# Gate logits from column groups of the array, and other work put at other places, in a fused attention and mixture-of-experts kernel

## The edit

- The four gate products of a tile now have the gate's weights as the stationary operand, widened from 8 to 32 columns (24 of them zeros), and write four separate groups of 32 partitions. ScalarE copies them to SBUF, and one more product with a matrix of ones and zeros (`pick`) adds the groups up and turns the logits back to rows.
- In the attention VectorE makes five pieces of low weights (two before), ScalarE six more of high weights; the target ahead of the first slot tile is ten low pieces (eight before).
- Row statistics have a buffer for each tile and two are made in the first round of the loop; the first choice takes five tiles instead of six.
- TensorE multiplies low rows by high weights ahead of high rows by low weights, except in the first slot tile. It runs 20 idle products in the routing instead of 14, 5 instead of 7 at the start, and one before each group of the placing products but the first.
- The load of Wq goes through ScalarE's queue, GpSimd looks at the branch for shared rows before it waits for the rows to add, and SyncE waits for the last scatters itself.

```diff
-        w_centred = sb("w_centred", [P, NCH, E])
+        w_centred = sb("w_centred", [P, NCH, GW])
+        pick = sb("pick", [P, E])
+        parts = sb("parts", [P, 2, P])
...
-        CHOICES = ((0, NT - 2), (NT - 2, NT))
+        CHOICES = ((0, NT - 3), (NT - 3, NT))
 
         HI_START, HI_WAIT, HI_ROUTE, HI_EACH = 2, 2, 20, 2
-        LO_EARLY, LO_EACH = 8, 3
-
-
-        START_IDLE, PLACE_IDLE, VALS_IDLE, CHOICE_IDLE, ROUTE_IDLE, GATHER_IDLE, TURN_IDLE = 9, 1, 7, 6, 14, 14, 2
+        HI_TILES = range(1, NT - 1)
+        LO_BODIES = range(2, NT - 1)
+        LO_EARLY, LO_EACH = 10, 3
+
+
+        START_IDLE, PLACE_IDLE, VALS_IDLE, CHOICE_IDLE, ROUTE_IDLE, GATHER_IDLE, TURN_IDLE = 9, 1, 5, 6, 20, 14, 2
...
+        def logits_bank(t):
+            return energy[:, 1, :] if t == NT - 1 else kv_bank if t == NT - 2 else small_bank
+
+        def parts_of(t):
+            return logits_bank(t)[:, P:2 * P]
...
-            sp.dma_start(w_small[:, 0, 0, :], Wq).then_inc(qk_loaded, 16)
...
-            sp.wait_ge(all_scattered, 1)
+            sp.wait_ge(n_used_done, 1)
+            used = sp.value_load(n_used[0:1, 0:1], min_val=MIN_TILES, max_val=SLOT_TILES)
+            for j in range(MIN_TILES - NG, MIN_TILES):
+                sp.wait_ge(scattered[j % NG], 16 * (j // NG + 1))
+
+            def landed_from(j):
+                with sp.If(used > j):
+                    sp.wait_ge(scattered[j % NG], 16 * (j // NG + 1))
+                    if j + 1 < SLOT_TILES:
+                        landed_from(j + 1)
+
+            landed_from(MIN_TILES)
...
-                if t + 3 < NT:
-                    root1(t + 3)
+                for i in range(3 if t == 0 else t + 4, min(t + 5, NT)):
+                    root1(i)
...
-                pool.wait_ge(y_sb, j + 1)
                 if j >= 2:
 
                     landed(j - 2)
@@ -428,6 +446,7 @@
 
                     with pool.If(clashes[j] > 0):
                         landed(j - 1)
+                pool.wait_ge(y_sb, j + 1)
...
+            act.dma_start(w_small[:, 0, 0, :], Wq).then_inc(qk_loaded, 16)
...
-                    act.wait_ge(logits_ps, t - 1)
+                    act.wait_ge(parts_ps, t - 1)
...
+            def parts_copy(t):
+                act.wait_ge(parts_ps, t + 1)
+                if t >= 2:
+                    act.wait_ge(logits_ps, t - 1)
+                act.copy(parts[:, t % 2, :], parts_of(t)).then_inc(parts_sb, 1)
...
+                if 2 <= t < NT - 1:
+                    parts_copy(t - 2)
+                if t in HI_TILES:
+                    split_hi(1)
+            parts_copy(NT - 3)
             gate_copy(NT - 1)
+            parts_copy(NT - 2)
+            parts_copy(NT - 1)
...
-                v.scalar_tensor_tensor(w_centred[:], small_bank[:, 0:E].rearrange("p (a e) -> p a e", a=1).to_broadcast([P, NCH, E]),
+                v.scalar_tensor_tensor(w_centred[:, :, 0:E], small_bank[:, 0:E].rearrange("p (a e) -> p a e", a=1).to_broadcast([P, NCH, E]),
...
+            v.wait_ge(consts, N_CONST)
+            v.tensor_reduce(pick[:], ident[:].rearrange("p (c w) -> p w c", w=GW)[:, 0:E, :], AX.X, ALU.add).then_inc(pick_done, 1)
...
-                if t == 1:
-                    centre_gate()
-                    split_lo(1)
                 if before:
                     residual(t - 1)
                     stats_2(t - 1)
                     mean_var2(t - 1)
-                if t + 3 < NT:
-                    stats1(t + 3)
-                    mean_var1(t + 3)
-                if t == 0:
-                    split_lo(1)
+                for i in range(3 if t == 0 else t + 4, min(t + 5, NT)):
+                    stats1(i)
+                    mean_var1(i)
+                if t == 1:
+                    centre_gate()
                 if t >= 3:
                     scale_logits(t - 3)
                     top(t - 3)
                     top_index(t - 3)
+                if t in LO_BODIES:
+                    split_lo(1)
                 if after:
                     normalise(t + 1)
+            decide(0)
             residual(NT - 1)
             stats_2(NT - 1)
             mean_var2(NT - 1)
-            scale_logits(NT - 3)
-            top(NT - 3)
-            top_index(NT - 3)
-            decide(0)
             split_lo(1)
-            for t in range(NT - 2, NT):
+            for t in range(NT - 3, NT):
...
-            split_lo(LO_EACH - 1)
+            split_lo(LO_EACH)
...
-            def gate_logits(t):
+            def gate_parts(t):
                 pe.wait_ge(gate_centred, 1)
                 pe.wait_ge(resT_sb, t + 1)
                 if t == NT - 1:
@@ -943,8 +968,13 @@
                 elif t >= 1:
                     pe.wait_ge(logits_used, t)
                 for c in range(NCH):
-                    mm = pe.matmul(logits_of(t), resT[:, t % 2, c, :], w_centred[:, c, :], start=(c == 0), stop=(c == NCH - 1))
-                mm.then_inc(logits_ps, 1)
+                    mm = pe.matmul(parts_of(t)[c * GW:(c + 1) * GW, :], w_centred[:, c, :], resT[:, t % 2, c, :], start=True, stop=True)
+                mm.then_inc(parts_ps, 1)
+
+            def gate_logits(t):
+                pe.wait_ge(pick_done, 1)
+                pe.wait_ge(parts_sb, t + 1)
+                pe.matmul(logits_of(t), parts[:, t % 2, :], pick[:], start=True, stop=True).then_inc(logits_ps, 1)
...
+            gate_sum()
             for t in range(NT):
                 if t + 2 < NT:
                     energies(t + 2)
                 values(t)
+                if 2 <= t < NT - 1:
+                    gate_logits(t - 2)
                 if t == 0:
                     keys_values(2)
-                    gate_sum()
                 if t == 2:
                     keys_values(3)
                 if t + 1 < NT:
@@ -973,11 +1005,15 @@
                 if t < NT - 2:
                     gate_turn(t)
                     if t >= 1:
-                        gate_logits(t - 1)
+                        gate_parts(t - 1)
             gate_turn(NT - 2)
+            gate_parts(NT - 3)
             gate_turn(NT - 1)
-            for t in range(NT - 3, NT):
-                gate_logits(t)
+            gate_parts(NT - 2)
+            gate_logits(NT - 3)
+            gate_logits(NT - 2)
+            gate_parts(NT - 1)
+            gate_logits(NT - 1)
             keep_busy(CHOICE_IDLE, idle_rows[:])
...
+                        if k or t:
+                            keep_busy(1, idle_rows[:])
...
-            def by_high_rows(j):
-                e = pe.value_load(exp_i[0:1, j:j + 1], min_val=0, max_val=E - 1)
+            def expert(j):
+                return pe.value_load(exp_i[0:1, j:j + 1], min_val=0, max_val=E - 1)
+
+            def product(j, e, xp, wp, start=False, stop=False):
+                for c in range(NCH):
+                    mm = pe.matmul(energy[:, j % 2, :], xp[:, j % 2, c * P:(c + 1) * P],
+                                   wp[:, bass.ds(e, 1), c, :].rearrange("p b h -> p (b h)"),
+                                   start=(start and c == 0), stop=(stop and c == NCH - 1))
+                return mm
+
+            def high_by_high(j, e):
                 if j < E:
                     pe.wait_ge(hi_split, PIECES * (j + 1))
                 if j >= 2:
                     pe.wait_ge(y_biased, j - 1)
                 pe.wait_ge(hi_turned, j + 1)
-                y = energy[:, j % 2, :]
-                for wp in (w_hi, w_lo):
-                    if wp is w_lo and j < E:
-                        pe.wait_ge(lo_split, PIECES * (j + 1))
-                    for c in range(NCH):
-                        pe.matmul(y, xgT_hi[:, j % 2, c * P:(c + 1) * P], wp[:, bass.ds(e, 1), c, :].rearrange("p b h -> p (b h)"),
-                                  start=(wp is w_hi and c == 0), stop=False)
-                return e
-
-            def by_low_rows(j, e):
+                product(j, e, xgT_hi, w_hi, start=True)
+
+            def high_by_low(j, e, stop):
+                if j < E:
+                    pe.wait_ge(lo_split, PIECES * (j + 1))
+                return product(j, e, xgT_hi, w_lo, stop=stop)
+
+            def low_by_high(j, e, stop):
                 pe.wait_ge(lo_turned, j + 1)
-                for c in range(NCH):
-                    mm = pe.matmul(energy[:, j % 2, :], xgT_lo[:, j % 2, c * P:(c + 1) * P],
-                                   w_hi[:, bass.ds(e, 1), c, :].rearrange("p b h -> p (b h)"), start=False, stop=(c == NCH - 1))
-                mm.then_inc(y_ps, 1)
+                return product(j, e, xgT_lo, w_hi, stop=stop)
 
             def multiply(j):
-                by_low_rows(j, by_high_rows(j))
+                e = expert(j)
+                high_by_high(j, e)
+                low_by_high(j, e, False)
+                high_by_low(j, e, True).then_inc(y_ps, 1)
 
             turn(0)
             keep_busy(TURN_IDLE, idle_rows[:], energy[:, 1, :])
-            first = by_high_rows(0)
+            first = expert(0)
```

(51 more changed lines are left out.)

## What the kernel has to compute

```python
def attn(pcd_up, pcd_down, Wq, Wk, Wv, Wskip):
    q = einsum('oc,bcn->bon', Wq, pcd_up)
    k = einsum('oc,bcm->bom', Wk, pcd_down)
    v = einsum('oc,bcm->bom', Wv, pcd_down)
    attention = softmax(einsum('bcn,bcm->bnm', q, k) / sqrt(C), axis=-1)
    return einsum('oc,bcn->bon', Wskip, pcd_up) + einsum('bnm,bcm->bcn', attention, v)
def ffn(x, W_gate, b_gate, W_e, b_e):
    _, top_idx = top_k(x @ W_gate + b_gate, 2)
    y_all = relu(einsum('bsd,edh->bseh', x, W_e) + b_e)
    return take_along_axis(y_all, top_idx[..., None], axis=2).mean(axis=2)
x = x + attn(layernorm(x), ctx_1024, Wq, Wk, Wv, Wskip)
x = x + ffn(layernorm(x), W_gate, b_gate, W_e, b_e)
```

## Baseline

| what | us |
|---|---|
| time, median of 3 (lowest, highest) | 165.18 (163.52, 165.25) |
| the profiled execution: its own time, its span | 163.87, 162.1 |
| busy in the span: TensorE, VectorE | 134.2, 105.5 |
| busy in the span: GpSimd, ScalarE | 93.1, 81.9 |

### Profiler output for the unedited kernel

How to read it: one execution, slowest core, us unless ns; L and a number is a source line. 1 busy time by engine, 2 the same in 40 slices (tenths; PEclk the granted TensorE clock), 3 DMA queues, 4 the chain that set the end, 5 groups by cost and what they waited for, 6 DMA issues and landing times.

```text
span 162.1 us, 2950 instructions
## 1 busy us (share of the span) xinstructions
PE 134.2 (83%) x789; PEld 92.2 (57%) x789; DVE 105.5 (65%) x237; ACT 81.9 (51%) x236; POOL 93.1 (57%) x109
## 2 busy tenths in 40 slices
PE   6859889899999999537989998677999999999100
PEld 2426466547657448213478886456888888888000
DVE  1669869698989778899749999853533453443100
ACT  3079893988886867990026773221422432242100
POOL 6520509939667689003775888787577844553610
PEclk9999999999999999995799999999999999999955
DMA  4899999991311336950566568898589766857760
GB/s 115 254 354 367 387 384 387 388 399 51 129 72 64 131 129 207 292 215 4 163 175 214 97 127 153 170 148 141 113 148 171 140 122 81 117 65 82 100 85 0
DMA packets 14641, 28.13 MB, mean 173 GB/s; under 512 B 2336, under 2 KB 3360, under 8 KB 14496
## 3 DMA queue, kind: packets, MB, share of 16 engines
q0 software_dynamic: 4480, 10.49, 36.1%
q1 hardware_dynamic: 9584, 16.78, 29.5%
q10 hardware_dynamic: 560, 0.66, 1.5%
HBM read 18.49 MB, written 9.44 MB: 172 GB/s over the span
## 4 chain that ended last, share of the span: by engine, by line
PE 47%; DVE 24%; ACT 9%; issue 7%; POOL 4%; DMA 2%; DVEq 1%; POOLq 1%; SPq 0%; ACTq 0%
PE energy L1024 17%; PE energy L1031 9%; DVE w_lo L683 7%; ACT probs L485 7%; PE turned L1007 4%; PE turned L849 3%; PE energy L889 3%; PE bank L916 3%; DMA w_small<-in_L_xattn_Wq_dram 2%; DVE negmax L585 2%; DVE xgT_lo L808 2%; PE bank L899 2%; DVE probs L595 2%; DVE res L600 2%; PE bank L946 2%
## 5 line engine op out<-in xcount | busy, mean ns | idle before, releaser
L431 POOL DMA_INDIRECT out_dram<-ysb,scatter_i x20 | 32.5, 1625 | 19.2 <-issue 12.1
L538 ACT CAST xgT_hi<-turned 128x512 fp32r<-128x512 f32 x20 | 11.8, 588 | 47.0 <-PE turned L1007 47.0
L411 POOL DMA_INDIRECT xg<-normed_rows,gather_i x20 | 21.4, 1071 | 16.9 <-DVE gather_i L792 11.1
L816 DVE TENSOR_TENSOR ysb<-energy,b_rep 128x512 f32<-128x512 f32 x20 | 13.8, 688 | 24.2 <-PE energy L1031 24.2
L1024 PE MATMUL energy<-w_lo,xgT_hi 128*128 x80 | 22.0, 396 | 4.1 <-DVE w_lo L683 4.1
L485 ACT ACTIVATE probs<-energy,negmax 128x128 f32<-128x128 f32 x64 | 22.5, 380 | 4.2 <-DVE negmax L585 4.2
L1024 PE MATMUL energy<-w_hi,xgT_hi 128*128 x80 | 23.4, 414 | 0.4 <-ACT xgT_hi L538 0.4
L1031 PE MATMUL energy<-w_hi,xgT_lo 128*128 x80 | 21.9, 395 | 0.0
L683 DVE TENSOR_TENSOR w_lo<-w_raw,w_hi 128x512 fp32r<-128x512 f32 x32 | 21.0, 679 | 0.8 <-issue 0.8
L1024 PEld LDWEIGHTS energy<-w_lo,xgT_hi 128*128 128x128 f32 x80 | 14.7, 188 | 8.6 <-issue 5.3
L391 POOL TENSOR_SCALAR xn<-res,mv,rstd 128x512 f32<-128x512 f32 x8 | 18.3, 2286 | 0.4
(11 more groups left out here) (122 smaller groups left out, 185.7 us busy)
## 6 DMA issues: line engine op xcount, KB each, us to landing
w_raw<-in_L_ffn_W_e_dram SPq DMA_DIRECT2D x8, 1024.0 KB, 13.6
out_dram<-res SPq DMA_DIRECT2D x8, 256.0 KB, 3.4
normed_rows<-xn SPq DMA_DIRECT2D x8, 256.0 KB, 2.2
b_rep<-in_L_ffn_b_e_dram SPq DMA_DIRECT2D x1, 1536.0 KB, 7.1
res<-in_x_dram SPq DMA_DIRECT2D x1, 1024.0 KB, 10.2
res<-in_x_dram ACTq DMA_DIRECT2D x2, 256.0 KB, 3.4
res<-in_x_dram SPq DMA_DIRECT2D x1, 512.0 KB, 5.1
b_rep<-in_L_ffn_b_e_dram SPq DMA_DIRECT2D x1, 512.0 KB, 3.4
```

The costliest lines, as they stand in the source:

```text
L411: pool.indirect_dma_start(xg[:, j % NX, :], None, rows2, bass.IndirectOffsetOnAxis(gather_i[:, j:j + 1], 0)).then_inc(gathered[j % NX], 16)
L431: pool.indirect_dma_start(out, bass.IndirectOffsetOnAxis(scatter_i[:, j:j + 1], 0), ysb[:, j % NG, :], None, bounds_check=TOKENS + P - 1, ...
```

## On the chip

The kernel now needs 5.8% less time.

The changed kernel takes 155.85 us (median of 10 runs, 153.92 to 157.91) against 165.72 us (163.52 to 167.75): 9.9 us less, the ratio 0.942 with a 95% interval of 0.936 to 0.949. The profiled execution's span is 152.5 us (its own time 154.23 us). I had predicted 160.8 us, 157.5 to 164.2. Medians and ranges count all runs; the ratios and their intervals leave out a kernel's runs that lie over 1.5% above its fastest, and without these the changed kernel's median is 154.8 us.

The account below looks back on a forecast made before the run. The prediction took TensorE as the attention's fullest engine, the gather as the limit behind the routing, and TensorE as full from 112 us; 1.0 - 0.4 + 1.2 + 1.8 + 0.9 = 4.5 us, from 165.2 to 160.7, predicted 160.8 (157.5 to 164.2).

Parts of the forecast that it names:

- The expert stage: Expert stage from 100 us: three low parts gone, needed last, 1.8 of 3.5 idle us gained; nothing changes from 112 us.
- The last tile's gate path: Gate of the attention's last tile: one more hop through ScalarE, 0.4 us lost.
- The attention: Attention: gate products cost TensorE about half, 2.4 us less; added casts and copies mostly fit, earlier statistics help: 1 us gained.
- The idle products: Behind the routing: more fillers keep the clock up, fourteen take about 3 us, not 5.19; gather becomes the limit: 1.2 us gained.
- The end: Kernel's end: a 0.72 us branch moves ahead of the wait for last rows, SyncE waits for scatters itself: 0.9 us gained.
- The strongest way to the other side: Attention: casts (3.7 us) and copies (some 2.4 us) delay ScalarE's exponentials; only 2.7 us come back later: 168.6 us.

## Review

### Why the prediction was right in its direction and wrong in its size

I had forecast 160.8 us and it became 155.85: twice the gain. The sum had five terms, and all were mis-sized, one of them with the wrong sign; of the largest gain I had counted about a third.

**The main cause.** TensorE no longer waits for the low parts of the experts' weights. These are its waits before, at slot tiles 5, 6 and 7 (start, us, instruction, idle time before it):

```profile
100.06 1.16 PE L1024 MATMUL energy<-w_lo,xgT_hi 128*128 x4 [0.72 <-DVE w_lo L683]
104.93 1.17 PE L1024 MATMUL energy<-w_lo,xgT_hi 128*128 x4 [1.41 <-DVE w_lo L683]
110.41 1.17 PE L1024 MATMUL energy<-w_lo,xgT_hi 128*128 x4 [2.01 <-DVE w_lo L683]
```

VectorE made the last one, two and three parts of these tiles only behind the bias of the tile before, which waits for TensorE. Their rounds took 4.19, 4.88 and 5.46 us instead of 3.2, 4.9 us in all. Two edits act on it: three more parts are made ahead, and the product that needs the parts comes last. With both put back the waits return (4.2 us) and the kernel takes 160.04 us instead of 155.85, 4.2 us; 1.4 us of that is, by its trace, a clock that fell after the last wait, as it had not in the kernel before. It is the largest share of the gain, 3.1 of the 9.6 us between the two traces once what GpSimd gave back is taken off. With only the parts put back it took 155.27 us, with only the order put back 155.81, neither apart from the noise: either edit alone is enough.

**The expert stage: the mechanism was right, the size wrong.** I had counted 1.8 of 3.5 idle us as gained, from the work that was removed. The step that failed is that count: three parts of 679 ns, taken once. What counted was the place in VectorE's order. Three parts made ahead take away the shortfall at each of three tiles, one, two and three parts, so six part-times: the whole wait went, and the time from the first product to the last bias fell from 69.23 to 64.11 us. Of these 5.1 us, 2.0 were given back, 3.1 are left: the last scatter began 4.32 us behind the last bias instead of 2.32, since GpSimd needs 3.19 us for a tile's gather and scatter, as long as TensorE's 3.21 for its products, and can't catch up any more. I had said that from 112 us on nothing changes, and missed this.

**The last tile's gate path: the wrong sign.** I had taken 0.4 us as lost to one more hop through ScalarE. The path from the last residual to the product that counts the choices became 1.6 us shorter. I had looked at the products and not at what VectorE does between the logits: the first choice (marking the two experts of each row for six tiles at once) and a low part stood between the logits of the sixth and the seventh tile. With the choice put back there (and the statistics), that stretch took 7.15 us again, as before, against 5.54. The hop itself costs 0.1 us: with the old gate products it was 5.42.

**The attention: 1 us forecast, 2.5 us in the trace between its first exponential and its last residual, and for another reason.** I had put it down to relief of TensorE first, with the earlier statistics as a help. With the old gate products put back the stretch takes 48.52 us instead of 48.33, so the four column groups gave 0.2 us there at most. With the statistics put back (and the choice) it is 49.67 us, 1.3 more. ScalarE had waited 5.5 us for the norm's shift from GpSimd before, and none after; the casts and copies fill that time. That they would mostly fit was right. The step that failed was to take the fullest engine, 9.66 of 10 us busy, for the one that sets the pace. The remaining 1.2 us (50.85 - 49.67) are not settled; the gate's sum, moved ahead of the loop, is the likeliest, and that is argued, not shown. The attention also begins later, 9.51 us instead of 9.02, as in every trace of a kernel with the changed start (9.51 to 10.43); I had not counted that, and no run shows which edit of the start it is.

**The idle products: the gather became the limit as forecast, half the size.** I had said that more products of zeros ahead keep the clock up and the fourteen behind the routing get short. In the changed kernel's trace the clock was 1.00 instead of 0.67 (an average of its two levels) and the fourteen took 3.18 us instead of 5.35:

```profile
71.26 3.18 PE L874 MATMUL turned<-idle_rows 128*128 128x512 f16 x14
...
75.81 0.66 PE L1045 MATMUL turned<-ident,xg 128*128 128x128 f32 x4 [1.37 <-DMA xg<-normed_rows,gather_i]
```

TensorE then waited 1.37 us for the gathered rows, which took 3.67 us to land: 0.6 us gained where I had said 1.2. More was not to be had: before, the rows had landed at 79.43 us, only 0.85 us ahead of the end of the fourteen (80.28). That the added products keep the clock up is not shown: no run puts them back, and with the same ones the clock fell in two of the seven traces of the changed kernel and its variants. There the fourteen took 4.53 and 4.62 us, but the stretch from the list of rows to the first expert product stayed at 5.72 and 5.79 us, beside 5.73 here, since the rows landed only as the fourteen ended. The Trainium skill ("TensorE: Matmul & The Clock Gate", Part 1) says that the array's clock is at half rate by default and that activity releases it; the trace agrees, 0.23 us for an idle product at a granted clock of 1.00 and 0.38 at 0.67 (means of the fourteen).

**The end: 0.9 us forecast, 2.2 measured, and the larger of two edits missed.** I had counted 0.72 us for a branch that moves ahead of the wait for the last rows. That was a misreading: the line of that piece, `L447` before and `L466` after, loads the next slot tile's flag and is no branch. It is still on the chain in the kernel with low parts and order put back, where GpSimd isn't behind (start, us, what):

```profile
151.63 0.03 POOLq L450
151.66 0.51 issue
152.17 0.72 POOLq L466
152.89 1.05 POOL out_dram L450
```

The branch that moved is `L429` of the kernel before:

```profile
152.21 0.05 POOLq L429
152.26 0.11 issue
```

From the last relu to the last scatter it became 0.80 us instead of 0.96. What gained was SyncE's own wait for the last scatters: 6.73 us from the last scatter's start to the end instead of 8.96, and 9.16 with the wait back on GpSimd (the kernel then took 157.31 us), which had tested its way to the number of slot tiles, waited, and signalled SyncE. The Trainium skill ("Advanced Engine Details and Errata", Control Flow Timing) gives about 108 ns for a compare-and-branch, an estimate of 0.9 us for the eight tests of that detour. In the traces these tests start 0.15 us apart, and those behind the last landing take 0.7 us with the signal; the rest of the 2.4 us is GpSimd's closing instruction, 3.34 us, which had to wait for them and now starts ahead of the landing.

Summed over the traces of before and after, the parts are 3.1 (low parts and order, with what GpSimd gave back taken off), 2.2 (end), 1.6 (choice), 1.3 (statistics), 0.6 (behind the routing) and -0.5 (start): 8.3 of the 9.6 us between the spans. The rest is the 1.2 us of the attention that are open. The strongest way to the other side that I had named, exponentials delayed by casts and copies, did not come about.

### What to carry to other kernels

When two engines work in fixed program order, count for each stage how many pieces are made ahead of the instruction that waits for the other engine, and how many are needed by then: a shortfall closes a loop between the engines. Here one, two and three pieces short at three tiles cost waits of 0.72, 1.41 and 2.01 us, so three pieces made ahead saved six. Before a stage's gain is summed to the end, divide every engine's work by the tiles: GpSimd's 3.19 us beside TensorE's 3.21 said where the gain would be given back. And where a wait only ends the program, let an engine that has nothing else to do hold it, so that the closing instructions of the others don't stand behind it.

### What the runs showed of the hardware

- A scatter that adds rows in DRAM takes about 4.9 us from issue to landing (4.97, 4.87 and 4.90 in the chain), and with each one waiting for the one two before it, two take 5.8 to 5.9 us (128.13, 134.07, 139.91): some 2.9 us a tile, close under TensorE's pace.
- A wait of TensorE can cost more than itself, and need not. With low parts and order put back it waited 0.75, 1.42 and 2.01 us at tiles 5, 6 and 7, the granted clock was 0.91 and then 0.75 in the windows around and behind the last wait, and four products took 1.91 us instead of 1.10, 1.4 us lost in that round. The same waits in the kernel before left the clock at 1.00; why is open.

```profile
105.00:110.00 5.00, 2.99 (x14) 2.23 (x13) 3.09 (x5) 1.12 (x2) 4.15 (x3) 0.91 0.84 174
110.00:115.00 5.00, 5.00 (x20) 4.02 (x20) 1.38 (x2) 1.12 (x2) 1.55 (x2) 0.75 0.63 120
```

- The same attention code took 48.3 us in one run and 49.8 in another, with the granted clock at 1.00 and 0.84 from 9 to 20 us. A difference of 1 us between two traces can be that alone.
- GpSimd's closing instruction (DRAIN) took 3.34 us where it started behind the last landing. Where it started before, it ended 1.7 us behind the landing.
